# First image chunk in two halves on two DMA queues, and one zero fill moved from VectorE to GpSimd, in a vision transformer block

**Profiler page.** One profiled execution on the slowest core, in us unless ns is written; L12 is line 12 of the kernel. 1 busy time (PEld: TensorE's weight loads), 2 busy tenths in 40 slices (PEclk: granted clock), 3 DMA queues, 4 the chain that ended last, 5 costly groups with the idle time before them and its releaser, 6 DMA issues.

```text
span 95.8 us, 2998 instructions
## 1 busy us (share of the span) xinstructions
PE 84.3 (88%) x1209; PEld 72.5 (76%) x1209; DVE 65.7 (69%) x173; ACT 48.8 (51%) x119; POOL 49.2 (51%) x70
## 2 busy tenths in 40 slices
PE   3997999999998997999989999999999999994300
PEld 2366999998876776979879699979999999872200
DVE  4858786749866849888636799699447665668520
ACT  0446670051345584478759447990737934255400
POOL 7702256542505999992992496988203351014410
PEclk9999999999999999999999999999999999999965
DMA  1999899999970532100000000000000000100121
GB/s 16 383 386 343 164 329 216 248 304 282 261 272 10 142 86 58 42 24 0 7 0 7 0 3 7 0 0 0 0 0 7 0 0 4 54 0 0 27 87 50
DMA packets 9581, 9.15 MB, mean 95 GB/s; under 512 B 3552, under 2 KB 8544, under 8 KB 9568
## 3 DMA queue, kind: packets, MB, share of 16 engines
q1 hardware_dynamic: 8704, 8.05, 29.4%
q10 hardware_dynamic: 816, 0.79, 2.4%
q0 software_dynamic: 48, 0.13, 0.5%
HBM read 7.65 MB, written 0.52 MB: 85 GB/s over the span
## 4 chain that ended last, share of the span: by engine, by line
PE 65%; DVE 11%; POOL 9%; issue 5%; ACT 4%; POOLq 1%; DVEq 0%
PE bank L375 32%; PE bank L367 11%; PE bank L430 5%; POOL ternary_space L1441 4%; PE bank L468 4%; PE bank L480 4%; PE bank L494 3%; PE bank L590 2%; ACT early_r L821 2%; DVE early L1228 2%; POOL fw_in L1496 2%; PE bank L617 1%; POOL early_r L1459 1%; DVE x L1212 1%; PE bank L511 1%
## 5 line engine op out<-in xcount | busy, mean ns | idle before, releaser
L375 PE MATMUL bank<-early_r 128*128 128x256 f32 x88 | 12.3, 288 | 1.3 <-ACT early_r L981 0.8
L375 PEld LDWEIGHTS bank<-early_r 128*128 128x128 f32 x88 | 11.1, 190 | 2.0 <-ACT early_r L981 1.2
L375 PE MATMUL bank<-late_r,w_hi 128*128 128x256 f32 x64 | 11.6, 286 | 0.0
L948 ACT ACTIVATE ff_space<-bank,b1c 128x256 f32<-128x256 f32 x16 | 8.0, 500 | 6.7 <-PE bank L375 6.7
L844 ACT ACTIVATE early<-turned_rows 128x64 f32<-128x64 f32 x16 | 4.1, 255 | 10.7 <-DVE turned_rows L1065 10.6
L375 PEld LDWEIGHTS bank<-late_r,w_hi 128*128 128x128 f32 x64 | 9.3, 189 | 0.1
L367 PE MATMUL bank<-cst,early 128*128 128x128 f32 x44 | 7.9, 295 | 1.1 <-DVE early L1303 1.0
L1419 POOL TENSOR_TENSOR rstd<-var,neg_half 128x1 f32<-128x1 f32 (+1 forms) x7 | 4.7, 672 | 7.7 <-DVE var L1079 4.0
L375 PE MATMUL bank<-w_hi,early_r 128*128 128x256 f32 x40 | 8.3, 286 | 0.0
L1027 DVE TENSOR_TENSOR early_r<-bank,early_r 128x512 fp32r<-128x512 f32 x10 | 6.6, 686 | 2.2 <-ACT early_r L821 2.0
L367 PEld LDWEIGHTS bank<-cst,early 128*128 128x128 f32 x44 | 5.3, 148 | 3.4 <-issue 1.5
(11 more groups left out here) (165 smaller groups left out, 222.0 us busy)
## 6 DMA issues: line engine op xcount, KB each, us to landing
ff_space<-in_L_attn_W_dram SPq DMA_DIRECT2D x2, 1024.0 KB, 8.4
early<-in_x_dram SPq DMA_DIRECT2D x3, 512.0 KB, 6.2
early<-in_L_tok_W_dram ACTq DMA_DIRECT2D x3, 256.0 KB, 3.5
x<-in_L_tok_pos_emb_dram SPq DMA_DIRECT2D x4, 128.0 KB, 7.0
out_dram<-early SPq DMA_DIRECT2D x4, 128.0 KB
cst<-in_consts_dram SPq DMA_DIRECT2D x1, 456.0 KB, 7.3
blocks<-k_rows SPq DMA_DIRECT2D x3, 128.0 KB, 3.7
a_in<-in_L_attn_A_dram SPq DMA_DIRECT2D x1, 256.0 KB, 6.9
```

The costliest lines, as they stand in the source:

```text
L375: ins = nc.tensor.matmul(dst, lhs[i][a], rhs[i][b], start=first and n == 0, stop=last and n == len(passes) - 1, skip_group_check=check)
L948: ins = nc.scalar.activation(dst, bank[j % 4][:, (j // 4) * D:(j // 4 + 1) * D], ACT.Gelu, bias=b1c[:, j:j + 1])
```

**Old kernel.**

| what | value |
|---|---|
| median of 3 runs | 98.58 us (97.36 to 98.71) |
| the profiled execution's own time | 97.61 us |
| its span | 95.8 us |
| busy PE, DVE, ACT, POOL | 84.3, 65.7, 48.8, 49.2 us |
| chain that ended last, PE, DVE, POOL | 65%, 11%, 9% |
| granted TensorE clock, mean | 0.979 |
| DMA engines, mean busy share, 2.4 to 26.3 us | 0.8 or more in every slice |

**Computes.**

```python
p = x.reshape(B, C, NP, PS, NP, PS).transpose(0, 1, 2, 4, 3, 5)
p = p.transpose(0, 2, 3, 1, 4, 5).reshape(B, NP * NP, C * PS * PS)
h = jnp.einsum('bnf,of->bno', p, W) + b + pos_emb          # where the change acts
# block: xn = layernorm(h); attention on xn, scan h' = tanh(h' @ A.T + xt @ Wb)
h = layernorm(h + block(h))
h = layernorm(h + bitlinear(h))     # Hadamard, 4-bit activations, ternary weight
```

**Modification.** SyncE's queue loads the first 64 partitions of image chunk 0. ScalarE's queue loads the other 64, after weight chunk 0 and before weight chunks 1 and 2. The two copies of channel 0 wait for both halves (32 instead of 16 on the semaphore). VectorE's fill of half of `v_blocks` is now done by GpSimd, which makes three fills, and the waits on the fills count accordingly.

```diff
+        def load_images(queue, c, half):
+            rows = slice(half * P // 2, (half + 1) * P // 2)
+            images = x.rearrange("b c (i r) w -> c b i (r w)", i=NP)[c, half * B // 2:(half + 1) * B // 2]
+            queue.dma_start(x_in[rows, c], images).then_inc(ld_x[c], 16)
...
             sp.dma_start(cst[:, 0:P], consts[:, 0:P]).then_inc(ld_ident, 16)
-            for c in range(CH):
+            load_images(sp, 0, 0)
+            for c in range(1, CH):
                 sp.dma_start(x_in[:, c], x.rearrange("b c (i r) w -> c b i (r w)", i=NP)[c]).then_inc(ld_x[c], 16)
...
-            sp.wait_ge(zeros_dve, 2)
-            sp.wait_ge(zeros_pool, 2)
+            sp.wait_ge(zeros_dve, 1)
+            sp.wait_ge(zeros_pool, 3)
...
             for c in range(CH):
+                if c == 1:
+                    load_images(act, 0, 1)
                 act.dma_start(w_in[:, c], tok_W.rearrange("(a p) (c f) -> p c a f", p=P, c=CH)[:, c]).then_inc(ld_w[c], 16)
-            act.wait_ge(ld_x[0], 16)
+            act.wait_ge(ld_x[0], 32)
...
-            for half in range(2):
-                nc.vector.memset((blocks, v_blocks)[half][:, 0:HPC // 2], 0.0).then_inc(zeros_dve, 1)
-            dve.wait_ge(ld_x[0], 16)
+            nc.vector.memset(blocks[:, 0:HPC // 2], 0.0).then_inc(zeros_dve, 1)
+            dve.wait_ge(ld_x[0], 32)
...
+            nc.gpsimd.memset(blocks[:, HPC // 2:], 0.0).then_inc(zeros_pool, 1)
             for half in range(2):
-                nc.gpsimd.memset((blocks, v_blocks)[half][:, HPC // 2:], 0.0).then_inc(zeros_pool, 1)
+                nc.gpsimd.memset(v_blocks[:, half * HPC // 2:(half + 1) * HPC // 2], 0.0).then_inc(zeros_pool, 1)
```

More of the change, by code:

```diff
@@ L1485, in _ @@
             ternary_part(wpos, 0, 1, ALU.is_gt)
-            pool.wait_ge(zeros_dve, 2)
-            pool.wait_ge(zeros_pool, 2)
+            pool.wait_ge(zeros_dve, 1)
+            pool.wait_ge(zeros_pool, 3)
             pool.wait_ge(k_rows_act, 2)
```

**Estimate beforehand.** TensorE's matmuls on ones, not a transfer, were taken to bound the first image transposes; an earlier chunk 0 would take 0.1 to 0.2 us off 98.58, giving about 98.4 us, range 97.4 to 99.0.

**Effect.** The edit cost 1.9% of the run time.

| what | before | after |
|---|---|---|
| median | 98.44 us of 4 runs (97.36 to 98.71) | 99.08 us of 4 runs (98.79 to 99.38) |
| ratio | | 1.0194, 95% interval 1.0144 to 1.0243 |
| the profiled execution's own time | 97.61 us | 98.87 us |
| its span | 95.8 us | 97.1 us |

A forecast was written before the change was run, and what follows sets the result against it.

The forecast's parts named there:

- The step that failed: Start of kernel: image chunk 0, half of it behind only 256 KB of weights on the second queue, lands at 5.2 to 5.6 us.
- the sum: What an earlier chunk 0 wins by the end: between 0 and 0.40 us, taken as 0.1 to 0.2 us off 98.58.
- TensorE, not the transfer: First eight microseconds: matmuls on ones, not a DMA, bound the first image transposes, until 7.04 us by timeline or 7.20 by chain.
- that side: Copies of chunk 0 ending half a microsecond earlier find TensorE occupied; at most 0.40 us of weight-load wait comes back.
- Moving the fill: VectorE loses its second fill of 1.76 us; GpSimd has room for a third, idling 3.83 us before its copy at 8.13.
- The other side: Second half, behind the weights, lands near 7.5 us; first image transposes slip about 1.5 us, to 100.1 us; slower by over 2%: 0.03.

**Why the prediction was wrong.**

**The main cause.** Loading the first image chunk in two halves of 64 partitions on two queues makes the start of the kernel wait for transfers that had been in time: the chunk is read at 7.45 us instead of 6.04, weight chunks 1 and 2 come late as well, and TensorE waits 1.03, 0.81 and 0.38 us for them. The kernel takes 1.0194 times as long (1.0144 to 1.0243). The loss is made in the first 23 us: in all seven kernels that were profiled, the time less the start of the first step of the recurrence is 75.7 to 76.3 us. Two things do it, and each alone gave most of the loss:

- The shape of the halves. With both 64-partition halves on one queue, and the weights as before, the ratio was 1.0175 (1.0117 to 1.0233), and the chunk was read at 8.28 us. With halves by columns (128 partitions each) on the same one queue it was 1.0048 (0.9989 to 1.0107), and the chunk was read at 7.06 us. (By the medians of all executions the two ratios are 1.014 and 1.009, so the shape's part is less sure than the intervals say.) The trace of the changed kernel has 205 GB/s while one 64-partition half moves; the kernel before had 447 GB/s with the chunk of 128 partitions.
- The second queue. With halves by columns on two queues the ratio was 1.0142 (1.0056 to 1.0227) with TensorE waiting for weight chunk 1; with weight chunk 1 put ahead of the half it was 1.0146 (1.0075 to 1.0217), with TensorE waiting 2.01 us for the half instead. These intervals overlap that of 1.0048 a little. Two mechanisms are seen in these traces, turns by packet and stretches with idle DMA engines; which of them makes the loss was not isolated.

The two losses do not add up to that of the change, since the waits for the images and for the weights overlap. How the 1.9% is shared between them is not settled. A single time of reading carries chance: a kernel with the loads unchanged and only the fill moved read its whole chunk at 7.66 us in the execution that was profiled.

**The step that failed.** The forecast was 98.4 us, a little faster. The prediction said that the chunk, with half of it behind only 256 KB of weights on the second queue, would be there at 5.2 to 5.6 us. The half behind the weights was through at about that time (its last packet ended at 5.33 us). The step that failed is the other half, which stayed on the first queue: having less to load, it was taken to come earlier, and it had no term of its own. It landed from about 5.9 to 7.43 us, and the chunk was read at 7.45. The estimate was counted in bytes: two queues share what the engines move, so less on each means an earlier chunk. The runs show in its place that a half of 64 partitions costs 48 to 72 us of engine time per MB, by the stretch, where the whole chunk took 39 (45 in the kernel with only the fill moved), and that the two queues come out even in packets, not bytes. From 8 to 9 us in the changed kernel 82 packets of one queue moved 0.30 MB, and 85 of the other 0.09 MB. From 5.1 to 7.5 us, while the late half was coming in, the weights on the second queue had 39.8% of the engines' time; before, while the chunk moved from 4 to 5 us, that queue had 2.2%. Nor did the sum have a term for weight chunks 1 and 2, which had been pushed behind the half.

The Trainium skill, "SBUF — State Buffer", section "Door 1: The DMA port swizzle", says that partitions 0 to 63 cover only 8 of SBUF's 16 DMA ports, and 64 to 127 the other 8. The trace agrees in size, 205 GB/s against 447. That the ports are what bounds it was not isolated: the halves by columns also read their source in another pattern. The Trainium skill, "DMA: Bandwidth & Descriptors", section "Queues, rings and completion order", says that each engine goes round its queues packet by packet; the counts of 82 against 85, and of 76 against 73 with weight chunk 1 ahead of the half, agree. The Trainium skill, "DMA: Bandwidth & Descriptors", section "Rules for kernel authors", says of two transfers to disjoint partition halves "Don't bother"; the ratio of 1.0194 agrees that nothing is won, and here it cost.

**What held.** TensorE, not the transfer, bounded this stretch before: its matmuls on ones kept it until 7.04 us. The chunk came 1.41 us later (7.45 against 6.04), and the image transposes only 0.90 us (7.94 against 7.04), so about 0.5 us of slack were there, and by this trace little for an earlier chunk to win. No kernel brought the chunk ahead of 6.04, so that side was only argued. Moving the fill was free, as said: alone it gave 1.0016 (0.9962 to 1.0069).

**The other side, named with the wrong half and priced too low.** The prediction named a landing near 7.5 us as the way to a slower kernel, with 100.1 us, and treated it as unlikely. The time came about (7.45), but by another way: the half that it named, the one queued behind the weights, was in time, and the half on the first queue was late. So that this time was met is luck. The 100.1 us was about 1 us too high for the median of 99.08 us, in part because the 0.5 us of slack was left out. It also started from 98.58 us, the median of three executions, where thirteen later ones of the same kernel had 97.53.

**What to carry to other kernels.**

A transfer that is just in time is not helped by a second queue as such. In the changed kernel both queues drew on the same 16 engines (76.8% and 24.4% of their time from 8 to 9 us) and came out even in packets, so ask what stands behind on either queue, and how large its packets are beside the neighbour's. If a load has to be split, split it so that each part still spans all 128 partitions; on one queue that gave 1.0048 where halves of 64 partitions gave 1.0175. And before bringing a transfer forward, look at what the engine that consumes it is doing then; here TensorE was occupied for half a microsecond after the chunk had been copied, so there was little to win and much to lose.

**What the runs showed of the hardware.**

- In half a microsecond of each, a 256 KB load to 64 partitions ran at 205 GB/s with the queue's packets filling 77% of 16 engines, and the 512 KB load to 128 partitions at 447 GB/s with 107%.
- Two queues with work on the same engines came out even in packets and not in bytes: 82 packets with 0.30 MB against 85 with 0.09 MB in one microsecond.
- Swapping two transfers on the slower queue moved the wait from one to the other (2.30 us for weight chunk 1, then 2.01 us for the half image) and left the ratio where it was, 1.0142 and 1.0146. The 2.30 us are from one execution, 2.1 us over that kernel's median.
- With a chunk split over two queues there were stretches in which the 16 engines were not full: 69.6% and 217 GB/s from 4 to 5 us in the changed kernel, where the kernel before had 108.0% and 436 GB/s. The reason is open.
- One 512 KB load, unchanged but for a fill moved elsewhere, was complete at 7.64 us in one execution and 6.02 in another; fourteen of its sixteen landings had come by 5.88 us in the late one, too.
